# Masking attention scores on VectorE instead of TensorE in a one-core MoE, latent attention, MoE block

## The chip, the cores and the metric

One core of one Trainium2 chip. The metric is the device time of one execution in microseconds (us); lower is better. Numbers with a decimal point are us unless another unit stands beside them.

## The reference

`x` has 2 sequences of 512 tokens with 256 features. The layer is `x = x + 0.5 ffn(norm(x))`, `x = x + attn(norm(x))`, `x = x + 0.5 ffn(norm(x))`. The `ffn` routes each token to 2 of 12 experts with a capacity; the change does not touch it. The attention has 16 heads, whose keys and values come from 64 latents a token:

```python
latents = x @ W_down.T
q = (x @ W_q.T)                     # 16 heads of 128
k, v = latents @ W_uk.T, latents @ W_uv.T
scores = q k^T / sqrt(128)          # per sequence and head, 512 x 512
scores = where(causal, scores, -inf)
ctx = softmax(scores) @ v
return ctx @ W_o.T
```

## The kernel before

Weights are folded first, so that the attention works on the 64 latents: `queries` gives two heads' queries in latent space (128 rows), `scores` multiplies them with the latents, `context` multiplies probabilities with the latents and a column of ones, which sums each row. Most operands are split in a high and a low 16-bit half, whose products TensorE adds up.

Eight pairs of heads follow each other, pair `i` having two heads. A head's causal score blocks (for each of 2 sequences, 4 query blocks `q` of 128 tokens with `q + 1` key blocks) are packed into 5 units that fill a PSUM bank of 512 columns each: `HEAD_UNITS` (lines 61 and 62) lists for each unit its parts (sequence, query block, first column). Units 0, 2 and 3 have two parts (384 and 128, 256 and 256, 384 and 128 columns), units 1 and 4 one of 512. A pair has 10 units. The queues are written by hand, one list for each engine, with semaphores between; seven pairs run in a loop `for j in 1..10: attention_step(i, j)`, the eighth without queries for a next pair. What one unit goes through:

1. TensorE, `scores` (line 1145): high and low latents, then, for each part, a matmul of `identb` and `maskneg` that adds -1e30 above the diagonal (line 1164).
2. VectorE, `row_max` (line 817): a negated maximum of each row into `nmax`; one reduction for 512 columns (line 823), two for 384 and 128 (line 827).
3. ScalarE, `exponent` (line 569): `prob = exp(score + nmax)`, one instruction for each part.
4. TensorE, `transposes` (line 1167): four 128x128 blocks.
5. ScalarE, `split` (line 578): cast to the high half `pT_hi`; VectorE, `split` (line 830): the rest, `pT_lo`.
6. TensorE, `context` (line 1175): waits for `pTlo_ready` of its unit.

The engines run these on different units at the same time. In step j, TensorE does `queries` (only j = 1 and 3, for the next pair's first and second 512 tokens), scores of unit j + 4, contexts of unit j, transposes of unit j + 2. VectorE takes contexts if unit j - 1 closed a sequence (`take_context`, line 835: a reciprocal of the sums, line 840, and a copy, line 841), then splits unit j + 1, then the maximum of unit j + 4, then, in j = 1 and 3, the low half of the queries (line 814). ScalarE does the exponentials of unit j + 3, in j = 1 and 3 the high half of the queries (line 566), then the cast of unit j + 2 (line 580). Contexts of the first sequence are complete after a head's third unit, of the second after its fifth, so they are taken in steps 3 and 5 and in 8 and 10. GpSimd divides them by the sums (`divide_context`, line 425) and splits the result. The sync engine (SP) moves query halves with four DMAs for each 512 tokens, once `u_lo` says that both halves are there (line 322).

## Time and profile before

| | us |
|---|---|
| median of 3 runs | 241.64 (241.52 to 241.77) |
| the profiled execution | 241.79 |
| its span, first to last instruction | 240.0 |
| TensorE busy | 232.4 |
| VectorE busy | 201.8 |
| ScalarE busy | 165.2 |
| GpSimd busy | 85.6 |

Outside the span lie 1.8 us of the execution. The granted TensorE clock is 1.00 of full speed, the higher level of 2.4 GHz, throughout. In the rows below PE is TensorE, PEld its weight loads, DVE VectorE, ACT ScalarE, POOL GpSimd, SPq the queue of the sync engine. A row's duration runs from an instruction's start to its end; instructions of one engine overlap at their edges, so the distance between two starts can be shorter than a row.

### The profile page before, as it was taken

Reading aid. Unit: us, or ns where it says so; the run is one execution under the profiler, and the core shown is the slowest. Engines: PE = TensorE matmul, PEld = TensorE weight load, DVE = VectorE, ACT = ScalarE, POOL = GpSimd, SP = SyncE. Lnnn points to the kernel's source line nnn. Section 1 sums busy time; section 2 is a strip of 40 time slices with the busy share of each in tenths; the row PEclk is TensorE's granted clock in tenths of the full one; section 3 lists DMA queues with packets and bytes.
Section 4 is the critical chain, followed back from the end, with each engine's and each line's share of the span. In section 5 each row is a group of like instructions: output and inputs, shape, how many; then the busy total and the mean of one; then the engine's idle time right before and its main releaser. Section 6 shows DMA issues by size and latency. Waiting matters only on the chain.

```text
span 240.0 us, 7215 instructions
## 1 busy us (share of the span) xinstructions
PE 232.4 (97%) x2620; PEld 175.4 (73%) x2620; DVE 201.8 (84%) x480; ACT 165.2 (69%) x320; POOL 85.6 (36%) x140
## 2 busy tenths in 40 slices
PE   8799999998999999999999999999999999999995
PEld 2455469846679788787887786887888888864474
DVE  3988789988899999899899999998999547368793
ACT  2667873885788889879798888887988400354660
POOL 8342775090024344345334343543255000300320
PEclk9999999999999999999999999999999999999999
DMA  6999963003021034142160250241504240000005
GB/s 214 242 384 330 203 154 87 4 0 87 3 55 38 3 77 98 32 99 44 44 131 0 66 109 21 73 83 44 116 15 90 44 46 0 3 0 3 0 1 175
DMA packets 43128, 19.30 MB, mean 80 GB/s; under 512 B 33820, under 2 KB 42856, under 8 KB 42856
## 3 DMA queue, kind: packets, MB, share of 16 engines
q1 hardware_dynamic: 41912, 17.91, 31.5%
q10 hardware_dynamic: 1200, 1.18, 1.5%
q8 instruction: 10, 0.16, 0.3%
q14 instruction: 6, 0.05, 0.1%
HBM read 7.55 MB, written 1.05 MB: 36 GB/s over the span
## 4 chain that ended last, share of the span: by engine, by line
PE 81%; DVE 9%; ACT 5%; DMA 2%; issue 1%; SPq 1%; DVEq 0%
PE bank L1172 15%; PE bank L981 12%; PE bank L1253 9%; PE bank L932 8%; PE bank L1162 7%; PE bank L1163 7%; PE bank L1185 4%; PE bank L1186 4%; PE bank L1187 4%; PE bank L1089 3%; PE bank L1164 3%; DMA X<-in_L_attn_x_dram 2%; DVE X L765 1%; PE bank L939 1%; DVE st L656 1%
## 5 line engine op out<-in xcount | busy, mean ns | idle before, releaser
L574 ACT ACTIVATE prob<-bank,nmax 128x384 f32<-128x384 f32 (+3 forms) x128 | 62.3, 527 | 10.8 <-DVE nmax L823 7.6
L832 DVE TENSOR_TENSOR pT_lo<-bank,pT_hi 128x512 f16<-128x512 f32 x80 | 54.7, 683 | 2.6 <-ACT pT_hi L580 1.8
L580 ACT CAST pT_hi<-bank 128x512 f16<-128x512 f32 x80 | 46.8, 586 | 10.2 <-PE bank L1172 9.8
L1172 PE MATMUL bank<-ident,prob 128*128 128x128 f32 x320 | 50.5, 280 | 0.6 <-ACT prob L574 0.6
L430 POOL TENSOR_TENSOR cst<-craw,rsum 128x256 f32<-128x256 f32 x30 | 18.4, 614 | 70.7 <-DVE craw L841 70.7
L1162 PE MATMUL bank<-latT_hi,wqo 128*128 128x384 bf16 (+3 forms) x128 | 38.2, 299 | 0.5 <-DMA wqo<-stage 0.5
L1185 PE MATMUL bank<-lat,pT_hi 128*128 128x65 bf16 x320 | 37.7, 193 | 0.3 <-DVE pT_lo L832 0.3
L1186 PE MATMUL bank<-lat,pT_hi 128*128 128x64 bf16 x320 | 37.9, 195 | 0.0
L1187 PE MATMUL bank<-lat,pT_lo 128*128 128x65 bf16 x320 | 37.5, 192 | 0.0
L1163 PE MATMUL bank<-latT_lo,wqo 128*128 128x384 bf16 (+3 forms) x128 | 36.6, 299 | 0.0
L823 DVE TENSOR_REDUCE nmax<-bank 128x1 f32<-128x512 f32 (+1 forms) x48 | 32.7, 682 | 1.9 <-PE bank L1164 1.9
L1172 PEld LDWEIGHTS bank<-ident,prob 128*128 128x128 f32 x320 | 33.6, 141 | 0.7 <-issue 0.7
L1185 PEld LDWEIGHTS bank<-lat,pT_hi 128*128 128x128 f16 x320 | 30.1, 96 | 5.3 <-issue 0.8
L1187 PEld LDWEIGHTS bank<-lat,pT_lo 128*128 128x128 f16 x320 | 30.2, 100 | 0.0
L1186 PEld LDWEIGHTS bank<-lat,pT_hi 128*128 128x128 f16 x320 | 30.0, 97 | 0.0
L1164 PE MATMUL bank<-maskneg,identb 128*128 128x128 bf16 x128 | 26.4, 219 | 0.0
L827 DVE TENSOR_REDUCE nmax<-bank 128x1 f32<-128x384 f32 x64 | 23.9, 414 | 2.3 <-PE bank L1164 2.3
L436 POOL TENSOR_TENSOR ffn_buf<-cst,woT_buf 128x256 f32 (+1 forms) x30 | 20.2, 672 | 5.7 <-POOL woT_buf L434 5.6
L1253 PE MATMUL bank<-Nv_hi,cT 128*128 128x256 bf16 x128 | 21.9, 273 | 0.0
L1253 PE MATMUL bank<-Nv_lo,cT 128*128 128x256 bf16 x64 | 17.4, 273 | 0.0
L1164 PEld LDWEIGHTS bank<-maskneg,identb 128*128 128x128 bf16 x128 | 12.5, 98 | 6.2
L1162 PEld LDWEIGHTS bank<-latT_hi,wqo 128*128 (+1 forms) x128 | 12.5, 98 | 4.4 <-issue 0.5
(179 smaller groups left out, 466.2 us busy)
## 6 DMA issues: line engine op xcount, KB each, us to landing
wqo<-stage SPq DMA_DIRECT2D x64, 64.0 KB, 2.0
wqo<-in_L_attn_W_o_dram SPq DMA_DIRECT2D x2, 1024.0 KB, 6.5
wqo<-in_L_attn_W_q_dram SPq DMA_DIRECT2D x1, 2048.0 KB, 14.0
out_dram<-X SPq DMA_DIRECT2D x8, 128.0 KB, 1.8
X<-in_L_attn_x_dram ACTq DMA_DIRECT2D x1, 512.0 KB, 7.0
cT<-in_L_attn_W_uk_dram SPq DMA_DIRECT2D x1, 512.0 KB, 15.7
cT<-in_L_attn_W_uv_dram SPq DMA_DIRECT2D x1, 512.0 KB, 11.2
cT<-in_L_ffn_w_dram SPq DMA_DIRECT2D x1, 384.0 KB, 4.9
```

What stands on the lines that cost most here:

```text
L574: last = nc.scalar.activation(prob[:, u % 2, cols], bank[SCORE_BANK[u]][:, cols], ACT.Exp, bias=nmax[:, u, n:n + 1])
L580: nc.scalar.copy(pT_hi[:, j % 2, :], bank[3 + j % 2][:, :]).then_inc(pThi_ready, 1)
L823: last = nc.vector.tensor_reduce(nmax[:, u, 0:len(parts)], src[:, :].rearrange("p (a n) -> p a n", a=len(parts)), AX.X, ALU.max, negate=True)
L832: nc.vector.tensor_tensor(pT_lo[:, j % 2, :], bank[3 + j % 2][:, :], pT_hi[:, j % 2, :], ALU.subtract).then_inc(pTlo_ready, 1)
L1162: mm(dst[:, cols], queries_of, latT_hi[:, keys], start=True, stop=False)
L1163: mm(dst[:, cols], queries_of, latT_lo[:, keys], start=False, stop=False)
L1164: last = mm(dst[:, cols][:, P * q:], identb[:, :], maskneg[:, :], start=False, stop=True)
L1172: last = nc.tensor.transpose(bank[3 + j % 2][:, blk(k)], prob[:, j % 2, blk(k)], ident[:, :])
L1185: mm(dst, p_hi, lat[:, n, 0:LAT + 1], start=(k == 0), stop=False)
L1186: mm(dst[:, 0:LAT], p_hi, lat[:, n, LAT + 1:2 * LAT + 1], start=False, stop=False)
L1187: last = mm(dst, p_lo, lat[:, n, 0:LAT + 1], start=False, stop=(k == q))
L1253: last = mm(bank[OUT_BANK[n]][:, 0:D], cT[:, i, part, n, :], Nv[w][:, i, :], start=(i == 0 and (part, w) == TERMS[0]), stop=(i == NP - 1 a ...
```

## The change

TensorE no longer adds the mask. `maskneg` becomes 512 columns wide, zeros but for the last 128, and VectorE's maximum becomes one instruction for each part that adds the mask, negates, writes the masked scores back to the bank and keeps the minimum. The exponentials then take `scale=-1`. VectorE gives up the second half of the queries' split: ScalarE copies the bank to `u_raw`, GpSimd makes both halves from it, and TensorE's ninth unit of scores waits for that copy only (`u_taken`). ScalarE also copies the second sequence's contexts, sums included; VectorE copies the first sequence's, and inverts all sums of a head in one instruction (`invert_sums`). The sync engine sends the high half of the queries before the low one is there. VectorE's and GpSimd's loops over the pairs are written out.

```diff
-        maskneg = sb("maskneg", [P, P], BF16)
+        maskneg = sb("maskneg", [P, SB * P], BF16)
...
-                    sp.wait_ge(u_lo, i * 2 + (t + 1))
-                    for side in range(2):
-                        for part in range(2):
+                    for part, ready in enumerate((u_hi, u_lo)):
+                        sp.wait_ge(ready, i * 2 + (t + 1))
+                        for side in range(2):
...
+            def split_second_queries(i):
+                pool.wait_ge(u_moved[1], i * 64)
+                pool.wait_ge(u_taken, i)
+                nc.gpsimd.tensor_copy(stage[:, 0, tokens(1)], u_raw[:, :]).then_inc(u_hi, 1)
+                pool.wait_ge(u_hi, i * 2 + 2)
+                nc.gpsimd.tensor_tensor(stage[:, 1, tokens(1)], u_raw[:, :], stage[:, 0, tokens(1)], ALU.subtract).then_inc(u_lo, 1)
...
+            def take_queries(i):
...
+                act.wait_ge(u_lo, i * 2)
+                act.wait_ge(u_ps, i * 2 + 2)
+                nc.scalar.copy(u_raw[:, :], bank[7][:, :]).then_inc(u_taken, 1)
...
-                                                bias=nmax[:, u, n:n + 1])
+                                                bias=nmax[:, u, n:n + 1], scale=-1.0)
...
+            def take_second_context(i, side):
...
+                src = bank[6][:, 0:SB * (LAT + 1)].rearrange("p (q l) -> p q l", q=SB)
+                act.wait_ge(clo_ready, i * (2 * B) + (side * B + B))
+                act.wait_ge(ctx_ps, i * (2 * B) + (side * B + B))
+                nc.scalar.copy(craw[:, 1, :, :], src).then_inc(ctx_free, 1)
...
             def attention_step(i, j, queries=True):
+                side, unit = divmod(j - 1, HU)
                 if not beyond(i, j + 3):
                     exponent(i, j + 3)
-                if queries and j in (1, 3):
-                    split_queries(i + 1, j // 2)
+                if j and unit == LAST_UNIT[1]:
+                    take_second_context(i, side)
+                if queries and j == 1:
+                    split_queries(i + 1, 0)
+                if queries and j == 3:
+                    take_queries(i + 1)
...
-                if len({q for _, q, _ in parts}) == 1:
-                    last = nc.vector.tensor_reduce(nmax[:, u, 0:len(parts)], src[:, :].rearrange("p (a n) -> p a n", a=len(parts)),
-                                                   AX.X, ALU.max, negate=True)
-                else:
-                    for n, (b, q, at) in enumerate(parts):
-                        last = nc.vector.tensor_reduce(nmax[:, u, n:n + 1], src[:, at:at + P * (q + 1)], AX.X, ALU.max, negate=True)
+                for n, (b, q, at) in enumerate(parts):
...
+                    last = nc.vector.tensor_tensor_reduce(
+                        out=src[:, at:at + P * (q + 1)], in0=src[:, at:at + P * (q + 1)], in1=maskneg[:, SEQ - P * (q + 1):SEQ],
+                        scale=-1.0, scalar=FAR, op0=ALU.add, op1=ALU.min, accum_out=nmax[:, u, n:n + 1])
...
-                nc.vector.reciprocal(rsum[:, b, :], src[:, :, LAT]).then_inc(rsum_ready, 1)
-                nc.vector.tensor_copy(craw[:, b, :, :], src[:, :, 0:LAT]).then_inc(ctx_free, 1)
+                nc.vector.tensor_copy(craw[:, b, :, :], src).then_inc(ctx_free, 1)
+
+            def invert_sums(i, side):
+
+                dve.wait_ge(ctx_free, i * (2 * B) + (side * B + 2 * B))
+                nc.vector.reciprocal(rsum[:, :, :], craw[:, :, :, LAT]).then_inc(rsum_ready, B)
...
-                if queries and j in (1, 3):
-                    split_queries(i + 1, j // 2)
+                if queries and j == 1:
+                    split_queries(i + 1, 0)
+                if j and unit == LAST_UNIT[-1]:
+                    invert_sums(i, side)
...
-                        pe.wait_ge(u_lo, i * 2 + 4)
+                        pe.wait_ge(u_taken, i + 1)
...
-                    mm(dst[:, cols], queries_of, latT_lo[:, keys], start=False, stop=False)
-                    last = mm(dst[:, cols][:, P * q:], identb[:, :], maskneg[:, :], start=False, stop=True)
+                    last = mm(dst[:, cols], queries_of, latT_lo[:, keys], start=False, stop=True)
```

VectorE's queue in steps 3 to 5, before: the steps begin with the copy of a context, or with the split (`pT_lo`), and the query split of step 3 stands after the maximum of unit 7 (`nmax 128x2`).

```order
L823 TENSOR_REDUCE nmax<-bank 128x2
L832 TENSOR_TENSOR pT_lo<-bank,pT_hi 128x512
L819 REGISTER_ALU
L827 TENSOR_REDUCE nmax<-bank 128x1 x2
L838 REGISTER_ALU
L840 RECIPROCAL rsum<-bank 128x4
L841 COPY craw<-bank 128x256
L832 TENSOR_TENSOR pT_lo<-bank,pT_hi 128x512
L819 REGISTER_ALU
L823 TENSOR_REDUCE nmax<-bank 128x1
```

The same place now, from the maximum of unit 7 (two parts of 256 columns) to the inversion at the end of step 5; ISA with `maskneg` is the masked maximum.

```order
L854 ISA bank,nmax<-bank,maskneg 128x256
L854 ISA nmax 128x1
L861 TENSOR_TENSOR pT_lo<-bank,pT_hi 128x512
L854 ISA bank,nmax<-bank,maskneg 128x384
L854 ISA nmax 128x1
L854 ISA bank,nmax<-bank,maskneg 128x128
L854 ISA nmax 128x1
L861 TENSOR_TENSOR pT_lo<-bank,pT_hi 128x512
L854 ISA bank,nmax<-bank,maskneg 128x512
L854 ISA nmax 128x1
L874 RECIPROCAL rsum<-craw 128x8
```

Each masked maximum has a 128x1 instruction behind it, and step 5's copy has left VectorE; its reciprocal stands behind the maximum of unit 9.

ScalarE's queue in steps 4 to 6 now, from the exponentials of unit 7 (`prob`, two parts) on.

```order
L591 ACTIVATE prob<-bank,nmax 128x256
L597 CAST pT_hi<-bank 128x512 [waits pT_ps]
L588 REGISTER_ALU
L591 ACTIVATE prob<-bank,nmax 128x384 [waits max_ready]
L591 ACTIVATE prob<-bank,nmax 128x128
L602 ISA
L604 COPY craw<-bank 128x260 [waits ctx_ps,clo_ready]
L597 CAST pT_hi<-bank 128x512 [waits pT_ps]
L588 REGISTER_ALU
L591 ACTIVATE prob<-bank,nmax 128x512 [waits max_ready]
```

The copy of the contexts stands between the exponentials of unit 8 and the cast of unit 7, where nothing stood before.

## Rows read from the trace of the kernel before

**Rows 1.** The page: busy us of each engine, share of the span, instructions.

```profile
PE 232.4 (97%) x2620; PEld 175.4 (73%) x2620; DVE 201.8 (84%) x480; ACT 165.2 (69%) x320; POOL 85.6 (36%) x140
```

**Rows 2.** One pair: us, busy PE, PEld, DVE, ACT, POOL, clock, DMA.

```profile
98.58:114.79 16.21, 16.21 (x223) 13.15 (x221) 15.44 (x36) 13.85 (x28) 6.74 (x12) 1.00 0.29 65
```

**Rows 3.** The chain in order of time: start, us, what; L1172 transposes, L932 queries.

```profile
100.03 1.29 PE bank L932 x6
...
102.24 0.47 PE bank L1172 x4
...
103.63 0.47 PE bank L1172 x4
...
104.95 0.47 PE bank L1172 x4
...
109.05 0.47 PE bank L1172 x4
...
167.12 0.47 PE bank L1172 x4
...
182.27 0.47 PE bank L1172 x4
```

**Rows 4.** The timeline of VectorE: start, us, engine, line, operation, [idle before].

```profile
4.58 0.75 DVE L650 BATCH_NORM_STATS2 st<-X 128x6 f32<-128x256 f32 x2 [3.07 <-DMA X<-in_L_attn_x_dram]
...
103.36 0.69 DVE L832 TENSOR_TENSOR pT_lo<-bank,pT_hi 128x512 f16<-128x512 f32 x1 [0.17 <-ACT pT_hi L580]
...
109.15 0.68 DVE L832 TENSOR_TENSOR pT_lo<-bank,pT_hi 128x512 f16<-128x512 f32 x1
...
110.94 0.74 DVE L827 TENSOR_REDUCE nmax<-bank 128x1 f32<-128x384 f32 x2
...
111.60 0.17 DVE L840 RECIPROCAL rsum<-bank 128x4 f32<-128x4 f32 x1
...
111.69 0.39 DVE L841 COPY craw<-bank 128x256 f32<-128x256 f32 x1
...
112.00 0.68 DVE L832 TENSOR_TENSOR pT_lo<-bank,pT_hi 128x512 f16<-128x512 f32 x1
...
112.60 0.68 DVE L823 TENSOR_REDUCE nmax<-bank 128x1 f32<-128x512 f32 x1
```

**Rows 5.** The timeline of ScalarE; same columns.

```profile
101.36 0.59 ACT L566 CAST stage<-bank 128x512 bf16<-128x512 f32 x1
...
102.75 0.59 ACT L580 CAST pT_hi<-bank 128x512 f16<-128x512 f32 x1 [0.80 <-PE bank L1172]
...
111.19 0.59 ACT L580 CAST pT_hi<-bank 128x512 f16<-128x512 f32 x1
...
111.72 0.84 ACT L574 ACTIVATE prob<-bank,nmax 128x384 f32<-128x384 f32 x2
```

**Rows 6.** The timeline of TensorE at the masks, L1164; same columns.

```profile
109.91 0.19 PE L1185 MATMUL bank<-lat,pT_hi 128*128 128x65 bf16 x1
...
113.69 0.22 PE L1164 MATMUL bank<-maskneg,identb 128*128 128x128 bf16 x1
...
113.75 0.22 PE L1162 MATMUL bank<-latT_hi,wqo 128*128 128x128 bf16 x1
```

**Rows 7.** The page: the group of the mask matmuls, busy us, mean ns.

```profile
L1164 PE MATMUL bank<-maskneg,identb 128*128 128x128 bf16 x128 | 26.4, 219 | 0.0
```

**Rows 8.** Groups by shape, ScalarE: a 256-element cast from a bank.

```profile
L521 ACT CAST w2T_hi<-bank 128x256 bf16<-128x256 f32 x1 | 0.4, 376 | 0.0
```

**Rows 9.** Groups by shape, GpSimd.

```profile
L434 POOL CAST woT_buf<-cst 128x256 f32 x28 | 11.1, 398 | 4.6 <-POOL cst L430 4.6
...
L402 POOL TENSOR_TENSOR cT<-ffn_buf,cT 128x512 bf16<-128x512 f32 x6 | 6.9, 1162 | 19.8 <-ACT cT L485 19.8
```

**Rows 10.** The page: the query DMAs; KB each, us to landing.

```profile
wqo<-stage SPq DMA_DIRECT2D x64, 64.0 KB, 2.0
```

**Rows 11.** One line, the query DMAs, L325: ns to issue one, min/median/max.

```profile
L325 SPq DMA_DIRECT2D wqo<-stage x64: 461/597/774, 53.0 to 169.9; - x64
```

More of the change, by code:

```diff
@@ L58, in bass_macaron_moe_mla_moe @@
     HUGE = 1.5e38
+    FAR = 3.4e38
     HEAD_UNITS = [[(0, 2, 0), (0, 0, 3 * P)], [(0, 3, 0)], [(0, 1, 0), (1, 1, 2 * P)],
@@ L178, in bass_macaron_moe_mla_moe @@
         stage = sb("stage", [P, 2, T], BF16)
+        u_raw = sb("u_raw", [P, HALF], F32)
         prob = sb("prob", [P, 2, SEQ], F32)
@@ L183, in bass_macaron_moe_mla_moe @@
         rsum = sb("rsum", [P, B, SB], F32)
-        craw = sb("craw", [P, B, SB, LAT], F32)
+        craw = sb("craw", [P, B, SB, LAT + 1], F32)
         cst = sb("cst", [P, B, SB, LAT], F32)
@@ L242, in bass_macaron_moe_mla_moe @@
         u_ps = sem("u_ps")
+        u_taken = sem("u_taken")
         u_hi = sem("u_hi")
@@ L358, in _ @@
                                     base=0, pattern=[[1, P]], channel_multiplier=-1)
-            nc.gpsimd.affine_select(out=maskneg[:, :], in_=maskneg[:, :], compare_op=ALU.is_ge, fill=-1e30,
+            nc.gpsimd.affine_select(out=maskneg[:, SEQ - P:SEQ], in_=maskneg[:, SEQ - P:SEQ], compare_op=ALU.is_ge, fill=-1e30,
                                     base=0, pattern=[[-1, P]], channel_multiplier=1)
@@ L429, in divide_context @@
                     pool.wait_ge(ctx_free, i * (2 * B) + (side * B + B + b + 1))
-                    nc.gpsimd.tensor_tensor(cst[:, b, :, :], craw[:, b, :, :],
+                    nc.gpsimd.tensor_tensor(cst[:, b, :, :], craw[:, b, :, 0:LAT],
                                             rsum[:, b, :].unsqueeze(2).to_broadcast([P, SB, LAT]), ALU.mult).then_inc(cst_ready, 1)
@@ L436, in divide_context @@
                     nc.gpsimd.tensor_tensor(lo, cst[:, b, :, :], hi, ALU.subtract).then_inc(clo_ready, 1)
-            with pool.Fori(0, NP - 1) as i:
+            def split_second_queries(i):
[4 more added lines that the diff above has]
+                nc.gpsimd.tensor_tensor(stage[:, 1, tokens(1)], u_raw[:, :], stage[:, 0, tokens(1)], ALU.subtract).then_inc(u_lo, 1)
+            for i in range(NP - 1):
+                split_second_queries(i + 1)
                 for side in range(2):
@@ L818, in row_max @@
                 u = j % UNITS
+                dve.wait_ge(const_step, 2)
                 dve.wait_ge(s_ps, i * UNITS + (j + 1))
@@ L854, in attention_step @@
                 side, unit = divmod(j - 1, HU)
-                if j and unit in LAST_UNIT:
-                    take_context(i, side, LAST_UNIT.index(unit))
+                if j and unit == LAST_UNIT[0]:
+                    take_context(i, side, 0)
                 if not beyond(i, j + 1):
@@ L888, in _ @@
             attention_step(0, 0)
-            with dve.Fori(0, NP - 1) as i:
+            for i in range(NP - 1):
                 for j in range(1, UNITS + 1):
```

## The prediction

> **What bounds the kernel now.** I went from the page to one pair of heads, and from there to single rows. The busy shares say that TensorE is at 97% and VectorE at 84% over the whole span [rows 1]. The table by stretches then gives one pass of the attention loop: 16.21 us, TensorE busy throughout, VectorE 15.44, ScalarE 13.85, GpSimd 6.74 [rows 2]. A busy TensorE need not be a TensorE at its limit, so the chain in order of time comes next [rows 3]. It shows the transposes that close each step. Steps without queries follow each other by 1.39 us (a unit of two parts, 102.24 to 103.63) or 1.32 us (of one, 103.63 to 104.95), and the steps j = 1 and j = 3 have 1.29 us of query matmuls on top. The chain stays on TensorE there: it is the bound.
>
> The second thing to see is how little room VectorE has beside it. From 103.36, where ScalarE's cast of 102.75 has just ended, until after 112.60 VectorE has next to no idle time [rows 4, 5]. Its low half of unit 9 ends at 109.15 + 0.68 = 109.83, and TensorE's first context matmul of that unit starts at 109.91 [rows 4, 6]: 0.08 us to spare. So two engines are balanced, and a gain on TensorE counts only as far as VectorE follows.
>
> **What the change takes from TensorE.** 128 mask matmuls go. Their group reads 26.4 us, 219 ns each [rows 7], but these records overlap: the matmul behind the one of 113.69 starts at 113.75 [rows 6]. The price is the distance, 0.055 us as a mean of this and of the two step lengths above (1.39 against 1.32). That is 16 x 0.055 = 0.87 us a pair and 7.0 us for eight pairs, if nothing else holds TensorE. A step without queries falls to 1.275 us, and the step's context matmuls begin 0.28 us after the step does: before, 109.91 less 109.52 (109.05 + 0.47) is 0.39, of which 0.11 were two masks [rows 3, 6].
>
> **What it does to VectorE.** Slots from start to start [rows 4]: 512 elements 0.60 (112.00 to 112.60), a pair of 384 and 128 elements 0.66 (110.94 to 111.60), a reciprocal 0.09, a copy of 256 elements 0.31. So one more instruction at equal elements costs 0.06. The masked maximum streams the same elements as the reduction, from the same bank, with a second source; the split, which also reads a bank and one tile, has the same 0.68 us row, so I keep the slots. New is that each masked maximum is followed by a 128x1 instruction that writes its result: 16 more a pair. No row of before shows one. Below, it costs nothing; above, it waits for the end of the row in front (0.08 past the slot) and takes a whole short row, 0.17: 0.25 us. I take 0.06, the price of one more instruction, to which it is nearest in kind; the reciprocal's 0.09 lies close by. A maximum in two parts then takes 0.66 + 2 x 0.06 = 0.78 and one in one part 0.66. Unit 2, one reduction before, becomes two parts.
>
> A rule of the Trainium skill speaks against the change here. "VectorE: DVE Perf Modes", section "Two Vector instructions with no wait between them", says that an operation which also writes out its accumulator is two instructions; no run yet shows what the second costs. "Vector Engine (DVE) Microarchitecture Reference", section 5.2, has about 75 ns of fixed cost an instruction, programs of several micro-operations included, where the rows give 60; by 75 the sum below would end some 0.8 us higher.
>
> Gone from VectorE in each pair are one query split (0.60), two copies (0.62) and two of four reciprocals (0.18): 1.40. Added are 16 reads (0.96) and two more instructions (0.12). Over a pair it ends lighter by about 0.3 us. But the query split leaves step 3, where VectorE waited anyway (its next split starts 0.02 us behind ScalarE's cast of 102.75 [rows 4, 5]), and the reads fall on every step.
>
> **What it does to ScalarE.** The copy of the second query half is as long as the cast that it replaces. New is the copy of the second sequence's contexts, in steps 5 and 10, between the exponentials and the cast. A 256-element cast from a bank has a row of 376 ns [rows 8]; a 512-element one has a row of 0.59 and a slot of 0.53 (111.19 to 111.72 [rows 5]), so the copy's slot is 0.33. This is on a path: the end of a maximum releases the exponentials 0.12 later (111.60 to 111.72), these take 0.73 in two parts (111.72 to 112.45), then comes the copy 0.33, then the cast 0.59, then 0.02 to VectorE. So VectorE's split of unit 7 cannot start before 0.12 + 0.73 + 0.33 + 0.59 + 0.02 = 1.79 us after its maximum of unit 8, while its own work between is 0.60 + 0.66 = 1.26 and the inversion 0.09. Behind the waiting split stands its next maximum.
>
> **The sum.** T0 is the end of step 3's transposes (102.24 + 0.47 = 102.71). VectorE starts unit 5 at T0 + 0.65 as before, and steps 4 to 8 take 1.38, 1.79 (by ScalarE), 1.38, 1.58 (one part and the remaining copy, 0.32) and 1.38. The low half is ready 0.71 after the start (a 0.68 row and 0.03 for the signal); TensorE wants unit k at T0 + 1.275 (k - 4) + 0.28:
>
> | unit | split starts | ready | wanted | late in all |
> |---|---|---|---|---|
> | 6 | 2.03 | 2.74 | 2.83 | 0 |
> | 7 | 3.82 | 4.53 | 4.11 | 0.42 |
> | 8 | 5.20 | 5.91 | 5.38 | 0.53 |
> | 9 | 6.78 | 7.49 | 6.66 | 0.83 |
> | 10 | 8.16 | 8.87 | 7.93 | 0.94 |
>
> At unit 11 the query matmuls cover VectorE again. A pair takes 16.21 - 0.87 + 0.94 = 16.28 us: **+0.07**, and over the six distances from the first pair's T0 to the seventh's +0.4. After that T0 (167.12 + 0.47 = 167.59) the last pair has no queries to catch up in. The same bookkeeping, with splits of units 11 to 15 at T0 + 9.63, 11.33, 12.71, 14.29 and 15.67, has the low half of unit 15 ready at T0 + 16.38; before, its context matmuls began at 182.27 + 0.47 + 0.39 = 183.13, T0 + 15.54 [rows 3]. That is **+0.8**, which I carry to the end. Ahead of the first T0 as many reads come as masks go, 0.06 against 0.055 each: 0.
>
> The rest at nothing, with its cover. The inversion wants ScalarE's copy, which ends as VectorE's maximum of unit 9 does; if not, it adds to the same wait. GpSimd gets one cast and one subtraction of 512 elements a pair: 1.16 us for the second, and at most 0.80 for the first, twice the row of 256 elements [rows 9]. It starts when the query copy is done: the cast in its place ended at 101.36 + 0.59, 0.76 before T0 [rows 5], and I allow 0.4 for a later start. It then ends, with the signals between, by T0 + 1.9. Two DMAs of the low part take 0.6 us each to issue and land 2.0 later [rows 10, 11], by T0 + 5.1; TensorE wants them in step 8, at T0 + 4 x 1.275 + 0.53 = 5.6. The cover is 0.5 us or more. Dividing contexts waits for the inversion at T0 + 3.4 and needs some 2 us for the first sequence; VectorE's next copy comes at T0 + 6.5. The wider mask is GpSimd work in the first 5 us, beside a load that VectorE waits for until 4.58 [rows 4].
>
> So +0.4 + 0.8 = +1.2 us on the profiled execution's 241.79, 243.0, and on the median of 241.64, 0.15 lower, **242.8**. For the read price between 0.03 and 0.09 it is 241.2 to 244.5.
>
> **Rivals.**
> - **The cover holds and TensorE stays the bound.** All 7.0 us are gained: 234.6. For it: over a whole pair VectorE would need some 14.7 us, less than TensorE's 15.3. Against it: 0.08 us of room at unit 9, and no queries in eight steps of ten. Chance 0.10.
> - **The read costs nothing**, hidden in the maximum in front. ScalarE's copy still holds unit 7, units 9 and 10 are late by 0.52, a pair takes 15.86 and the last pair loses nothing: 6 x -0.35 = -2.1, 239.5. It decides below a price of 0.03, where the sum falls under -0.5. For it: the read takes no input. Against it: every short row here has a slot of its own. Chance 0.22.
> - **The read waits for the maximum to end**, 0.15 instead of 0.06. Seven reads lie on the path to unit 10: 0.63 more a pair, 16.91; fourteen on that to unit 15. 6 x 0.70 + 0.8 + 1.3 = +6.3, 247.9. For it: the read needs the last element's result. Against it: the split, too, follows a reduction at 0.60, before the row's end. Chance 0.20.
> - **The second query half comes late**, because GpSimd is more than 0.5 us behind the times above; if it is 0.5 beyond the cover, TensorE waits that long in step 8 of seven pairs: +3.5 on top, 246.3. For it: GpSimd issues in order, with the divisions in the same queue. Against it: it has 9.5 us free a pair. Chance 0.05.
> - The forecast, VectorE and ScalarE taking TensorE's place in the steps without queries: 0.43.
>
> **How the numbers follow.** A measurement of this kernel can tell 0.2%, 0.5 us. Faster holds the first two rivals but 0.02, and 0.03 of the forecast: 0.33. Same is 0.12 of the forecast and 0.03 at the edges of others: 0.15. Slower is the rest, 0.52. The range runs from 238.4, a little below the free read, to 248.0, the waiting read; it leaves out the first rival and reads dearer than that, 0.17 together.
>
> **What would show it.** Right: pairs near 16.3 us; TensorE idle before context matmuls, released by VectorE's low half, none in the steps with queries; VectorE idle before the split of units 7 and 12, released by ScalarE's cast behind the copy; 128x1 rows on VectorE with slots near 0.06. Wrong: pairs near 15.3 with TensorE unbroken (cover held), 128x1 rows without a slot of their own, or masked maxima with other slots than 0.60.

## The result and the profile after

The changed kernel takes **242.61 us** (242.48 to 244.00, 13 runs) against 241.65 for the kernel before in the same series: ratio 1.0038, 95% interval 1.0023 to 1.0053. It is slower by 1.0 us. The prediction had 242.8, slower by 1.2, in a range of 238.4 to 248.0.

The page of the profiled execution after, busy us and instructions (before: [rows 1]), and the groups of the masked maximum, its read, and the context matmuls' weight loads:

```profile
PE 228.7 (95%) x2492; PEld 166.8 (69%) x2492; DVE 199.7 (83%) x587; ACT 165.9 (69%) x335; POOL 97.7 (41%) x154
...
L854 DVE CUSTOM_DVE_ANT_0 bank<-bank,maskneg 128x384 f32<-128x384 f32 (+3 forms) x128 | 60.7, 506 | 2.1 <-PE bank L1199 2.0
...
L1220 PEld LDWEIGHTS bank<-lat,pT_hi 128*128 128x128 f16 x320 | 30.0, 96 | 17.5 <-issue 13.6
...
L854 DVE DVE_READ_ACCUMULATOR2_ANT nmax<- 128x1 f32 x128 | 18.1, 141 | 0.0
```

TensorE has 128 instructions fewer and is 3.7 us less busy, yet the span grew from 240.0 to 240.9. VectorE has 107 instructions more, although the reads of one column alone are 128 (others went), and is 2.1 us less busy. So both engines that shared the bound do less, and the kernel is slower.

The table by stretches shows it on the pair that answers to [rows 2], columns as there:

```profile
98.03:114.30 16.27, 15.83 (x206) 12.05 (x206) 15.04 (x48) 13.90 (x31) 8.43 (x15) 1.00 0.32 65
```

The pair takes 16.27 us against 16.21, and TensorE is no longer busy throughout: what the masks gave back, 0.87 us at the forecast's price, went into waits. VectorE's timeline of that pair, from the low half of unit 5 on (start, us, engine, line, operation, idle before; compare [rows 4]):

```profile
103.00 0.69 DVE L861 TENSOR_TENSOR pT_lo<-bank,pT_hi 128x512 f16<-128x512 f32 x1 [0.48 <-ACT pT_hi L597]
103.61 0.56 DVE L854 CUSTOM_DVE_ANT_0 bank<-bank,maskneg 128x384 f32<-128x384 f32 x1
104.08 0.14 DVE L854 DVE_READ_ACCUMULATOR2_ANT nmax<- 128x1 f32 x1
104.08 0.33 DVE L854 CUSTOM_DVE_ANT_0 bank<-bank,maskneg 128x128 f32<-128x128 f32 x1
104.33 0.14 DVE L854 DVE_READ_ACCUMULATOR2_ANT nmax<- 128x1 f32 x1
104.33 0.69 DVE L861 TENSOR_TENSOR pT_lo<-bank,pT_hi 128x512 f16<-128x512 f32 x1
104.93 0.69 DVE L854 CUSTOM_DVE_ANT_0 bank<-bank,maskneg 128x512 f32<-128x512 f32 x1
105.54 0.14 DVE L854 DVE_READ_ACCUMULATOR2_ANT nmax<- 128x1 f32 x1
105.71 0.20 DVE L874 RECIPROCAL rsum<-craw 128x8 f32<-128x8 f32 x1
106.13 0.69 DVE L861 TENSOR_TENSOR pT_lo<-bank,pT_hi 128x512 f16<-128x512 f32 x1 [0.21 <-ACT pT_hi L597]
...
108.06 0.69 DVE L854 CUSTOM_DVE_ANT_0 bank<-bank,maskneg 128x512 f32<-128x512 f32 x1
108.67 0.14 DVE L854 DVE_READ_ACCUMULATOR2_ANT nmax<- 128x1 f32 x1
108.67 0.42 DVE L869 COPY craw<-bank 128x260 f32<-128x260 f32 x1
109.01 0.68 DVE L861 TENSOR_TENSOR pT_lo<-bank,pT_hi 128x512 f16<-128x512 f32 x1
```

The read's row starts where the next instruction's row starts, except where that one waits. So it is priced from starts alone: the two-part maximum takes 104.33 - 103.61 = 0.72, the one-part maximum 108.67 - 108.06 = 0.61. The low half of unit 7 waits at 106.13 for ScalarE's cast. ScalarE's timeline says why: the context copy stands between exponentials and cast, as forecast.

```profile
104.50 0.84 ACT L591 ACTIVATE prob<-bank,nmax 128x384 f32<-128x384 f32 x2 [0.27 <-DVE nmax L854]
105.23 0.38 ACT L604 COPY craw<-bank 128x260 f32<-128x260 f32 x1
105.49 0.61 ACT L597 CAST pT_hi<-bank 128x512 f16<-128x512 f32 x1
```

TensorE's first context matmuls of units 6, 7, 9 and 10 then start at (timeline of L1220):

```profile
105.16 0.19 PE L1220 MATMUL bank<-lat,pT_hi 128*128 128x65 bf16 x1
...
106.97 0.19 PE L1220 MATMUL bank<-lat,pT_hi 128*128 128x65 bf16 x1 [0.37 <-DVE pT_lo L861]
...
109.74 0.20 PE L1220 MATMUL bank<-lat,pT_hi 128*128 128x65 bf16 x1
...
111.16 0.19 PE L1220 MATMUL bank<-lat,pT_hi 128*128 128x65 bf16 x1
```

T0 of this pair is the end of step 3's transposes in the chain,

```profile
101.87 0.48 PE bank L1207 x4
```

that is 102.35, so they stand at T0 + 2.81, 4.62, 7.39 and 8.81. Against the "wanted" column of the prediction they are late by 0, 0.51, 0.73 and 0.88; forecast were 0, 0.42, 0.83 and 0.94.

For comparing kernels one mark serves: VectorE's low half of unit 5, the first after T0, in the first, second, seventh and eighth pair, and the last low half of all. After, those of the first, second, seventh and eighth pair are

```profile
70.29 0.69 DVE L861 TENSOR_TENSOR pT_lo<-bank,pT_hi 128x512 f16<-128x512 f32 x1 [0.47 <-ACT pT_hi L597]
...
86.73 0.69 DVE L861 TENSOR_TENSOR pT_lo<-bank,pT_hi 128x512 f16<-128x512 f32 x1 [0.48 <-ACT pT_hi L597]
...
168.14 0.69 DVE L861 TENSOR_TENSOR pT_lo<-bank,pT_hi 128x512 f16<-128x512 f32 x1 [0.48 <-ACT pT_hi L597]
...
182.79 0.68 DVE L861 TENSOR_TENSOR pT_lo<-bank,pT_hi 128x512 f16<-128x512 f32 x1
```

and five pairs lie between the second and the seventh, (168.14 - 86.73) / 5 = 16.28 each. The table reads the others alike, each ratio against the runs of before of its own series (medians 241.65 to 241.77); "tail" is from the seventh pair's mark to the last low half of the attention, fourteen units further, with no query matmuls among them (the last of these start at 165.8, before that mark).

| kernel | median | ratio to before, 95% | pair | tail |
|---|---|---|---|---|
| before | 241.65 | | 16.22 | 19.29 |
| after | 242.61 | 1.0038 [1.0023, 1.0053] | 16.28 | 20.26 |
| e1 queries back | 242.73 | 1.0054 [1.0035, 1.0073] | 16.31 | 20.26 |
| e2 before, no mask anywhere | 239.46 | 0.9918 [0.9905, 0.9930] | 15.92 | 19.27 |
| e3 copy behind cast | 242.56 | 1.0037 [1.0024, 1.0050] | 16.18 | 20.63 |
| e4 contexts back | 241.03 | 0.9977 [0.9967, 0.9987] | 16.09 | 19.83 |
| e5 masked maximum alone | 242.41 | 1.0034 [1.0020, 1.0048] | 16.23 | 19.95 |
| e6 after, plain maximum, no mask anywhere | 239.61 | 0.9910 [0.9897, 0.9923] | 15.93 | 19.51 |
| e7 e3, last inversion early | 241.76 | 1.0003 [0.9994, 1.0012] | 16.20 | 19.93 |
| e8 e4, mixed mask | 239.92 | 0.9927 [0.9914, 0.9939] | 15.97 | 19.63 |
| e9 two-part masks by TensorE | **239.20** | 0.9893 [0.9847, 0.9938] | 15.89 | 19.42 |
| e10 all masks by TensorE | 241.07 | 0.9966 [0.9945, 0.9988] | 16.21 | 19.12 |
| e11 both halves sent together | 243.60 | 1.0082 [1.0050, 1.0114] | 16.29 | 20.26 |
| e12 four inversions | 241.84 | 0.9995 [0.9981, 1.0010] | 16.23 | 19.96 |

Some executions of e9 and e11, the profiled ones among them, show a mean granted clock of 0.91 in the first 20 us (e9: 239.16 to 239.21 without it, e11: 243.23 to 243.60), so their heads are not compared row by row here.

### The profile page after: what moved, and what is told of

Same layout as the page of the kernel before. It is cut to its first block, busy times and chain, and to the rows that moved or that the text cites. A ratio compares the mean times of both kernels' runs of the same rounds, so it can differ in the third digit from the quotient of the medians.

```text
span 240.9 us, 6971 instructions
## 1 busy us (share of the span) xinstructions
PE 228.7 (95%) x2492; PEld 166.8 (69%) x2492; DVE 199.7 (83%) x587; ACT 165.9 (69%) x335; POOL 97.7 (41%) x154
## 4 chain that ended last, share of the span: by engine, by line
PE 60%; DVE 19%; ACT 9%; issue 8%; DMA 2%; ACTq 0%; DVEq 0%
PE bank L1017 12%; PE bank L968 11%; PE bank L1288 8%; PE bank L1207 8%; DVE bank L854 6%; ACT pT_hi L597 4%; PE bank L1125 3%; PE bank L1220 3%; DVE pT_lo L861 3%; PE bank L1198 3%; PE bank L1199 3%; DMA cT<-in_L_ffn_w_dram 2%; ACT prob L591 2%; PE bank L1221 2%; PE bank L1222 2%
## 5 line engine op out<-in xcount | busy, mean ns | idle before, releaser
L854 DVE CUSTOM_DVE_ANT_0 bank<-bank,maskneg 128x384 f32<-128x384 f32 (+3 forms) x128 | 60.7, 506 | 2.1 <-PE bank L1199 2.0
L597 ACT CAST pT_hi<-bank 128x512 f16<-128x512 f32 x80 | 47.5, 594 | 8.1 <-PE bank L1207 8.1
L1220 PEld LDWEIGHTS bank<-lat,pT_hi 128*128 128x128 f16 x320 | 30.0, 96 | 17.5 <-issue 13.6
L1220 PE MATMUL bank<-lat,pT_hi 128*128 128x65 bf16 x320 | 37.7, 193 | 4.4 <-DVE pT_lo L861 3.9
L1198 PE MATMUL bank<-latT_hi,wqo 128*128 128x384 bf16 (+3 forms) x128 | 37.2, 299 | 0.0
L1199 PE MATMUL bank<-latT_lo,wqo 128*128 128x384 bf16 (+3 forms) x128 | 34.0, 299 | 0.0
L439 POOL TENSOR_TENSOR ffn_buf<-cst,woT_buf 128x256 bf16<-128x256 f32 x30 | 20.2, 673 | 2.4
L854 DVE DVE_READ_ACCUMULATOR2_ANT nmax<- 128x1 f32 x128 | 18.1, 141 | 0.0
L1199 PEld LDWEIGHTS bank<-latT_lo,wqo 128*128 (+1 forms) x128 | 12.5, 98 | 4.6
L405 POOL TENSOR_TENSOR cT<-ffn_buf,cT 128x512 bf16<-128x512 f32 x6 | 6.9, 1164 | 19.8 <-ACT cT L496 19.8
```

Source lines behind the costliest of these rows:

```text
L597: nc.scalar.copy(pT_hi[:, j % 2, :], bank[3 + j % 2][:, :]).then_inc(pThi_ready, 1)
L854: last = nc.vector.tensor_tensor_reduce(out=src[:, at:at + P * (q + 1)], in0=src[:, at:at + P * (q + 1)], in1=maskneg[:, SEQ - P * (q + 1) ...
L1198: mm(dst[:, cols], queries_of, latT_hi[:, keys], start=True, stop=False)
L1199: last = mm(dst[:, cols], queries_of, latT_lo[:, keys], start=False, stop=True)
L1220: mm(dst, p_hi, lat[:, n, 0:LAT + 1], start=(k == 0), stop=False)
```

## The experiments

**e1: is VectorE's total the bound?** The second query half goes back to ScalarE and VectorE.

```diff
-                split_second_queries(i + 1)
...
-                if queries and j == 1:
-                    split_queries(i + 1, 0)
-                if queries and j == 3:
-                    take_queries(i + 1)
+                if queries and j in (1, 3):
+                    split_queries(i + 1, j // 2)
...
-                        pe.wait_ge(u_taken, i + 1)
+                        pe.wait_ge(u_lo, i * 2 + 4)
```

> The changed kernel (242.61 us) with the second query half cast by ScalarE and subtracted by VectorE again, in step 3, and nothing for GpSimd to split. Theory A (VectorE is late only in the steps without queries, and the split of 0.60 us fits into step 3, where TensorE multiplies queries): a pair 16.27 to 16.35, the whole 242.6 to 243.2. Rival B (VectorE's total of work sets the pace): 0.60 us on each of seven pairs, +4.2, 246.8. Rival C (GpSimd's split was late and held TensorE in step 8): faster than 242.2, and TensorE's idle time before the scores of step 8 gone.

It takes 242.73, 0.12 more, as theory A has it. The 0.60 us more on VectorE in each of seven pairs cost nothing that can be told from noise. In step 3 its next low half waits for ScalarE's cast anyway (after, the mark's row has 0.48 idle in front of it); the query split goes into that idle time.

```profile
102.44 0.69 DVE L840 TENSOR_TENSOR stage<-bank,stage 128x512 bf16<-128x512 f32 x1
103.06 0.69 DVE L858 TENSOR_TENSOR pT_lo<-bank,pT_hi 128x512 f16<-128x512 f32 x1
```

So this part of the change relieves VectorE where it was not short.

**e2: what are the masks worth on TensorE?**

```diff
-                    mm(dst[:, cols], queries_of, latT_lo[:, keys], start=False, stop=False)
-                    last = mm(dst[:, cols][:, P * q:], identb[:, :], maskneg[:, :], start=False, stop=True)
+                    last = mm(dst[:, cols], queries_of, latT_lo[:, keys], start=False, stop=True)
```

> The kernel before (241.65 us) without the 128 mask matmuls: the causal mask is left out, all else is as before; VectorE takes plain maxima. Theory A (TensorE gains 0.87 us a pair, and VectorE, with its copies and its query split but no reads, lets about a third of it through): a pair near 15.9, 239.4, between 238.6 and 240.2, VectorE's low half ending the waits of the context matmuls. Rival B (TensorE alone is the bound): 7.0 us less, 234.6, a pair of 15.3 with TensorE unbroken. Rival C (VectorE is the bound already): 241.4 to 241.8.

It takes 239.46, theory A to the tenth. Of 7.0 us of matmul starts that vanish, 2.2 come through, and the pair is 0.30 shorter instead of 0.87. In the table of waits for 98.0 to 114.3 TensorE's loads now wait for VectorE's low half, which they did not before; 0.9 us more of their idle time has no releaser in the table.

```profile
PEld bank L1184 <- DVE pT_lo L832: 0.5, 2, 0.3
```

**e3: the copy on ScalarE's path.** The copy moves behind the cast, the inversion behind the low half of the next step.

```diff
-                if j and unit == LAST_UNIT[1]:
-                    take_second_context(i, side)
...
                 if not beyond(i, j + 2):
                     split(i, j + 2)
+                if j and unit == LAST_UNIT[1]:
+                    take_second_context(i, side)
```

> The changed kernel (242.61 us) with ScalarE's copy of the second sequence's contexts behind its cast instead of in front, and VectorE's inversion one step later. Theory A (the copy lies on the path from the maximum of unit 8 to the split of unit 7): the split of unit 7 starts 0.4 to 0.6 us earlier after the transposes of step 3, later units gain 0.15 to 0.25 of it, in all 0.8 to 1.8 us less, 240.8 to 241.8. Rival B (the copy is hidden, VectorE's own work sets all later splits): 242.4 to 242.8. Rival C (the copy now delays the next exponentials instead): 242.8 or more, with ScalarE's exponentials behind the copy.

It takes 242.56, rival B by its time, but not by its reason. The pairs did gain, 0.10 each. Against more of it stands a new wait: TensorE's next contexts need the bank that the later copy empties. The table of waits for 98.0 to 114.3 (waiter, releaser, us in total, times, longest) has

```profile
PEld bank L1222 <- ACT craw L604: 0.6, 1, 0.6
```

And of what the pairs gained, some 0.5 us, the tail lost 0.4: 20.63 against 20.26. Its timeline shows VectorE idle in front of the last inversions, waiting for GpSimd:

```profile
185.53 0.19 DVE L874 RECIPROCAL rsum<-craw 128x8 f32<-128x8 f32 x1
186.27 0.69 DVE L861 TENSOR_TENSOR pT_lo<-bank,pT_hi 128x512 f16<-128x512 f32 x1 [0.54 <-ACT pT_hi L597]
187.66 0.18 DVE L881 RECIPROCAL rsum<-bank 128x4 f32<-128x4 f32 x1 [0.70 <-POOL ffn_buf L439]
```

The one inversion comes at 185.53, GpSimd divides the first sequence only after it, and `normalise_last` may not overwrite `rsum` before GpSimd is done.

**e7: is that the tail?** e3, with the first sequence inverted at its copy in the last pair alone.

```diff
+                if b == 0 and i == NP - 1:
+                    nc.vector.reciprocal(rsum[:, b, :], src[:, :, LAT]).then_inc(rsum_ready, 1)
                 nc.vector.tensor_copy(craw[:, b, :, :], src).then_inc(ctx_free, 1)
...
-                nc.vector.reciprocal(rsum[:, :, :], craw[:, :, :, LAT]).then_inc(rsum_ready, B)
+                first = 1 if i == NP - 1 else 0
+                nc.vector.reciprocal(rsum[:, first:, :], craw[:, first:, :, LAT]).then_inc(rsum_ready, B - first)
```

> The kernel with ScalarE's copy behind the cast (242.56 us), and in the last pair alone the first sequence's sums inverted with their copy, as before the change, so that GpSimd can divide them at once. Theory A (that kernel gained 0.5 us in the pairs and lost it at the end, where the one inversion holds GpSimd's division and that holds VectorE's last normalisation for 0.70 us): 0.5 to 0.8 us less, 241.8 to 242.1, VectorE's idle 0.70 us before its last inversions gone. Rival B (TensorE or ScalarE holds the last normalisation as well): 242.3 to 242.7.

It takes 241.76, 0.80 less: theory A, 0.04 beyond its interval. The same inversion has no idle time in front of it now:

```profile
187.01 0.17 DVE L884 RECIPROCAL rsum<-bank 128x4 f32<-128x4 f32 x1
```

In the changed kernel itself GpSimd's low part ends at 187.64, when VectorE is free at 187.58 (a low half of 186.98 and its slot of 0.60): the two chains end nearly together, and mending this one alone would give back some 0.1 (an estimate; no run does only this).

**e4: the copy off ScalarE.** Both contexts are copied by VectorE again; one inversion stays.

```diff
-                if j and unit == LAST_UNIT[1]:
-                    take_second_context(i, side)
...
-                if j and unit == LAST_UNIT[0]:
-                    take_context(i, side, 0)
+                if j and unit in LAST_UNIT:
+                    take_context(i, side, LAST_UNIT.index(unit))
```

> The changed kernel (242.61 us) with both sequences' contexts copied by VectorE again (0.32 us each, twice a pair), and one inversion a head. Theory A (ScalarE's copy holds VectorE by about as much as the copy costs VectorE itself): within 0.5 us of the changed kernel or up to 1.0 faster, 241.6 to 242.9, VectorE's wait for ScalarE's cast before the split of unit 7 gone. Rival B (VectorE's total of work sets the pace): 0.64 us on each of seven pairs, +4.5, 247.1.

It takes 241.03, 1.58 less than after: beyond what theory A allowed, and faster than the kernel before. VectorE does 0.34 us more per copy, and its low half of unit 7 starts earlier in the pair:

```profile
103.08 0.69 DVE L859 TENSOR_TENSOR pT_lo<-bank,pT_hi 128x512 f16<-128x512 f32 x1 [0.47 <-ACT pT_hi L597]
...
104.41 0.42 DVE L867 COPY craw<-bank 128x260 f32<-128x260 f32 x1
104.75 0.68 DVE L859 TENSOR_TENSOR pT_lo<-bank,pT_hi 128x512 f16<-128x512 f32 x1
...
106.06 0.65 DVE L859 TENSOR_TENSOR pT_lo<-bank,pT_hi 128x512 f16<-128x512 f32 x1
```

From unit 5 to unit 7 it takes 106.06 - 103.08 = 2.98; after, 106.13 - 103.00 = 3.13. The wait for ScalarE's cast in front of unit 7 is gone. The copy costs more on ScalarE, the engine with more idle time, since there it stands in a chain that VectorE waits for.

**e5: the masked maximum by itself.** Before, with L1164 gone and the masked maximum in `row_max`; nothing else of the change, and VectorE's loop over pairs written out.

```diff
-                if len({q for _, q, _ in parts}) == 1:
-                    last = nc.vector.tensor_reduce(nmax[:, u, 0:len(parts)], src[:, :].rearrange("p (a n) -> p a n", a=len(parts)),
-                                                   AX.X, ALU.max, negate=True)
...
+                    last = nc.vector.tensor_tensor_reduce(
+                        out=src[:, at:at + P * (q + 1)], in0=src[:, at:at + P * (q + 1)], in1=maskneg[:, SEQ - P * (q + 1):SEQ],
+                        scale=-1.0, scalar=FAR, op0=ALU.add, op1=ALU.min, accum_out=nmax[:, u, n:n + 1])
```

> The kernel before (241.65 us) with the mask in VectorE's maxima and no mask matmuls, and nothing else of the change: queries, context copies and four inversions a pair stay where they were. Theory A (the query split was under cover, ScalarE's copy costs 1.6 us and the extra inversions 0.09 each; a two-part masked maximum takes 0.72 us, a one-part one 0.61): between the run without masks (239.46) and the changed kernel, a pair 16.15 to 16.25, the whole 241.3 to 242.3. Rival B (an accumulator read costs 0.06 us, as the prediction had it): a pair 16.4 or more, 243.0 to 244.5. Rival C (the move of the query split and of the copies was what let the masked maxima in, VectorE's total sets the pace): 0.6 us and more on each pair, 246 or more.

It takes 242.41, 0.1 above theory A's interval and 0.6 under rival B's. Against e2 the masked maximum costs 2.95 us, more than the 2.2 that the missing masks bring.

**e6: the same price in the changed kernel.** `row_max` of before in the changed kernel, with the causal mask left out.

> The changed kernel (242.61 us) with plain maxima as before and no mask anywhere: the causal mask is left out, the rest of the change stays. Theory A (a read costs 0.03 us in a two-part maximum and 0.01 in a one-part one, the second part of unit 2 0.06 more; about 0.3 us in the steps without queries): 0.2 to 0.3 us less a pair and 0.3 to 0.5 in the last pair, 240.6, between 239.8 and 241.2. Rival B (0.06 us a read): 0.6 us a pair and 0.8 at the end, 238.0 or less. Rival C (the masked maxima cost nothing more than plain ones): 242.4 to 242.8.

It takes 239.61, 3.0 less: 0.2 under theory A's interval and 1.6 above rival B's. It is the 2.95 of e5 again, and here VectorE's loop is written out on both sides, so the loop is not what costs. The slots say where it lies: two plain parts take 0.67, the two parts of 256 in one reduction 0.60:

```profile
102.78 0.75 DVE L857 TENSOR_REDUCE nmax<-bank 128x1 f32<-128x384 f32 x2
103.45 0.69 DVE L862 TENSOR_TENSOR pT_lo<-bank,pT_hi 128x512 f16<-128x512 f32 x1
...
108.59 0.68 DVE L853 TENSOR_REDUCE nmax<-bank 128x2 f32<-128x512 f32 x1
109.19 0.68 DVE L862 TENSOR_TENSOR pT_lo<-bank,pT_hi 128x512 f16<-128x512 f32 x1
```

Masked, all two-part maxima take 0.72. That is 0.05 a unit, 0.12 where one reduction took both parts, 0.01 for one part. Small prices; the 0.75 us shorter tail shows how they add up where no queries give VectorE time to catch up.

**e12: the inversions.** e4 with `reciprocal` at each copy, as before.

```diff
+                nc.vector.reciprocal(rsum[:, b, :], src[:, :, LAT]).then_inc(rsum_ready, 1)
                 nc.vector.tensor_copy(craw[:, b, :, :], src).then_inc(ctx_free, 1)
...
-                if j and unit == LAST_UNIT[-1]:
-                    invert_sums(i, side)
```

> The kernel with both contexts copied by VectorE (241.03 us) with each sequence's sums inverted at its copy again, four inversions a pair of 0.09 us for two of 0.11. Theory A (of the four, three fall into steps without queries and VectorE sets the pace there): 0.05 to 0.1 us more a pair, up to 0.1 back at the end, 241.4, between 241.2 and 241.7. Rival B (the inversions lie under cover): 240.9 to 241.1. Rival C (all that lies between this kernel and the one with masked maxima alone, 242.41, is the inversions): 242.2 to 242.5.

It takes 241.84, 0.81 more, a little over theory A: 0.14 a pair and 0.13 in the tail. Inverting both sequences at once is a part of the change that pays.

**e11: the head.** SyncE sends both parts of a query half when the low part is there.

```diff
-                    for part, ready in enumerate((u_hi, u_lo)):
-                        sp.wait_ge(ready, i * 2 + (t + 1))
-                        for side in range(2):
+                    sp.wait_ge(u_lo, i * 2 + (t + 1))
+                    for side in range(2):
+                        for part in range(2):
```

> The changed kernel (242.61 us) with SyncE's query DMAs as before the change: both parts of a query half are sent when the low part is ready, not the high part as soon as it is ready. Theory A (the head's gain of 0.4 us, which the prediction had at nothing, is this: the first eight query DMAs start 0.7 us earlier, and TensorE no longer waits 0.5 us for them before the first scores; in the loop the transfers are under cover): the first pair 0.4 us later, the pairs as they were, 243.0, between 242.9 and 243.2. Rival B (the head's gain comes from the masks that TensorE no longer multiplies): 242.5 to 242.7. Rival C (the loop needs the early high part, since GpSimd's low part is late): 0.3 us and more on each pair, 245.

It takes 243.23 to 243.60, 0.6 to 1.0 more than after: theory A by its kind, but 0.03 to 0.4 beyond its interval, and no row here accounts for the excess. The pair and the tail did not move. The chain of e11 goes through SyncE's queue and the DMA to the first scores, as that of the kernel before does; that of the changed kernel does not. And the table of waits for 50 to 62 us has TensorE waiting for the transfers, which that of the changed kernel has not.

```profile
54.28 0.50 SPq L328
...
56.10 2.05 DMA wqo<-stage
...
58.29 0.32 PE bank L1198
```

```profile
PE bank L1198 <- DMA wqo<-stage: 0.4, 1, 0.4
```

**e8, e9, e10: which masks to move.** e8 is e4 with unit 2's mask on TensorE and a plain reduction for it, and e7's early inversion. e9 does the same for units 0, 2, 3 and 8, e10 for all units.

```diff
+                if u in MASKED_BY_PE:
+                    if len({q for _, q, _ in parts}) == 1:
+                        last = nc.vector.tensor_reduce(nmax[:, u, 0:len(parts)], src[:, :].rearrange("p (a n) -> p a n", a=len(parts)),
+                                                       AX.X, ALU.max, negate=True)
...
-                                                bias=nmax[:, u, n:n + 1], scale=-1.0)
+                                                bias=nmax[:, u, n:n + 1], scale=1.0 if u in MASKED_BY_PE else -1.0)
...
+                    if u in MASKED_BY_PE:
+                        last = mm(dst[:, cols][:, P * q:], identb[:, :], maskneg[:, SEQ - P:SEQ], start=False, stop=True)
```

> The kernel with both contexts copied by VectorE (241.03 us), with two more edits: the mask of unit 2 (two parts of 256) goes back to TensorE, its maximum is one plain reduction again, and in the last pair the first sequence's sums are inverted with their copy. Theory A (VectorE sets the pace in step 8, where the two-part masked maximum takes 0.72 us against 0.60 for the one reduction; TensorE, which waits there, takes two mask matmuls of 0.055 under cover): 0.08 to 0.12 us less a pair and 0.1 to 0.2 at the end, 240.2, between 239.9 and 240.6. Rival B (TensorE pays the masks in full and VectorE's gain ends in another wait): 240.9 to 241.6.

> The mixed kernel (239.92 us), with the masks of three more two-part units (0, 3 and 8) back on TensorE and plain maxima for them: VectorE masks units 1, 4, 5, 6, 7, TensorE the two-part units whose maxima fall into steps without queries. Theory A (VectorE still sets the pace there; a plain two-part maximum takes 0.67 us against 0.72, and TensorE's 0.11 more a unit fits into what it waits, about 0.5 us a pair): 0.05 to 0.15 us less a pair, 239.2, between 238.8 and 239.6. Rival B (the two engines are in balance already, TensorE's 0.3 us a pair comes back in full): 240.2 to 242.0.

> The same kernel with all masks on TensorE and plain maxima throughout: what is left of the change is the second query half split by GpSimd and one inversion for both sequences, with the contexts copied by VectorE as before. Theory A (TensorE is the bound as in the kernel before, so what is taken from VectorE buys nothing by itself): pairs of 16.2 us, 241.2 to 241.8. Rival B (what is taken from VectorE is worth what it was worth beside masked maxima, 1.4 us): 240.0 to 240.6.

e8 takes 239.92 and e9 239.20, both theory A; e9 is 2.5 us under the kernel before and 3.4 under the changed one. Two-part masks are cheap on TensorE, which waits in those steps, and dear on VectorE, which does not. e10 takes 241.07, between its theories. Its pairs are those of the kernel before, 16.21, as theory A had it: with all masks on TensorE relief of VectorE buys nothing per pair. The 0.6 us that it gained lies outside: its mark in the first pair comes 0.4 earlier (70.41 against 70.81, e11's effect) and its tail is 0.17 shorter.

**The books.** Each step is a difference of two medians:

| step | runs | us |
|---|---|---|
| masks off TensorE | e2 - before | -2.19 |
| masked maxima on VectorE | e5 - e2 | +2.95 |
| queries: GpSimd's half, early sending | e12 - e5 | -0.57 |
| one inversion for two sequences | e4 - e12 | -0.81 |
| second contexts copied by ScalarE | after - e4 | +1.58 |
| sum | after - before | +0.96 |

The third line is the early sending: the first mark of e5 stands at 70.83 and that of e12 at 70.31, while their pairs and tails are alike (16.23 and 16.23, 19.95 and 19.96). By e1, GpSimd's half is worth nothing.

```profile
70.83 0.69 DVE L833 TENSOR_TENSOR pT_lo<-bank,pT_hi 128x512 f16<-128x512 f32 x1
...
70.31 0.69 DVE L859 TENSOR_TENSOR pT_lo<-bank,pT_hi 128x512 f16<-128x512 f32 x1 [0.47 <-ACT pT_hi L597]
```

## Why the prediction was right, and where it was right by luck

**The mechanism** held: TensorE gives the bound to VectorE and ScalarE in the steps without queries. TensorE waits for low halves at units 7, 9 and 10; VectorE waits for ScalarE's cast at unit 7; from unit 10's load (111.12) until 119.00, over the steps with queries, TensorE's loads wait for nothing. Runs e2 and e6 rule out the rival in which the cover holds: without any masked maximum on VectorE 2.0 to 2.2 of the 7.0 us come through. The waiting read is ruled out by the slots, the late second query half by e1.

**The price of a mask on TensorE**, 0.055, does not follow from the two distances that the prediction names, 0.06 and 0.07. It came out about right: where nothing holds them, transposes after follow each other by 1.27,

```profile
102.99 0.63 PE L1207 MATMUL bank<-ident,prob 128*128 128x128 f32 x4
...
104.26 0.63 PE L1207 MATMUL bank<-ident,prob 128*128 128x128 f32 x4
...
105.53 0.63 PE L1207 MATMUL bank<-ident,prob 128*128 128x128 f32 x4
```

0.05 less than before where one mask went and 0.12 less where two did. That is 0.92 a pair, where the forecast had 0.87.

**The pair**: forecast 16.28, measured 16.28; six distances +0.4, measured (168.14 - 70.29) - (168.24 - 70.81) = +0.42, with the marks of the first and the seventh pair. That this agrees so closely is luck, as two of its terms were off and cancelled. The price of a read, 0.06, was too high: a masked two-part maximum takes 0.72 and not 0.78, a one-part one 0.61 and not 0.66. So the low half of unit 10 starts at T0 + 7.98 and not 8.16. Left out was TensorE's start: the "ready" column has 0.71 from the start of a low half to the first context matmul; where TensorE waits, it is 0.84 (106.13 to 106.97), 0.73 (109.01 to 109.74) and 0.83. (So the 0.08 us behind the low half of unit 9 before, read there as room, is no more than this start takes.) With the slots alone unit 10 would be late by 7.98 + 0.71 - 7.93 = 0.76, with the start as well by 0.88, as measured. The price of a read by itself would have led to the rival in which it costs nothing, 239.5; its condition, a price under 0.03, came true (0.01 in one part, 0.025 a read in two), and by the prediction's own working such a price meant less than 241.2. The time did not follow, as that rival had neither the start nor the 0.05 to 0.12 more of two-part units.

The Trainium skill, "VectorE: DVE Perf Modes", section "Two Vector instructions with no wait between them", says that an operation which also writes out its accumulator is two instructions; the trace agrees, with 128 rows of 141 ns each, but their cost in slots is 0.01 to 0.03. The Trainium skill's 75 ns of fixed cost an instruction, in "Vector Engine (DVE) Microarchitecture Reference", section 5.2, would have given a larger sum; the trace does not bear it out for the read.

**ScalarE's copy** was forecast at 1.79 from unit 6 to unit 7 and took 106.13 - 104.33 = 1.80; here too two terms cancelled, a copy of 105.49 - 105.23 = 0.26 for 0.33 and a release of the exponentials of 104.50 - 104.33 = 0.17 for 0.12. What the sum did not say is how much the whole edit costs: the +0.07 a pair was a balance of a large gain and a large loss, and e4 shows 1.58 us of loss in this copy alone.

**The head**, forecast at 0, gained 0.5 (first mark 70.29 against 70.81). What failed is not the balance of reads and masks there: e5 has both and its first mark is that of before (70.83 against 70.81). What failed is that nothing else was counted. SyncE's new order was described in the change and priced nowhere: TensorE waited 0.5 us for those transfers before, by the table of waits of the kernel before for 50 to 62 us,

```profile
PE bank L1162 <- DMA wqo<-stage: 0.5, 1, 0.5
```

and e11 puts that, and some more, back. The first and the eighth mark of the kernel before, for this and the next sum, are

```profile
70.81 0.69 DVE L832 TENSOR_TENSOR pT_lo<-bank,pT_hi 128x512 f16<-128x512 f32 x1 [0.17 <-ACT pT_hi L580]
...
182.19 0.68 DVE L832 TENSOR_TENSOR pT_lo<-bank,pT_hi 128x512 f16<-128x512 f32 x1
```

**The tail**, forecast at +0.8, measured 20.26 - 19.29 = +0.97. The prediction carried unit 15's delay to the end. By the marks its low half comes (182.79 - 168.14) - (182.19 - 168.24) = 0.70 later, and the four units behind it, which the prediction did not count, add 0.27. A second chain, GpSimd's division behind the one inversion, which the prediction had under cover, ends 0.1 later still (e3, e7).

Together -0.52 + 0.42 + 0.97 = +0.87, the span's 0.9. What remains open is the 0.1 between that and the medians, within the runs' spread.

## What to carry to other kernels

Where two engines alternate as the bound, cost an edit in the steps where the bound is, not in the total: 0.60 us a pair taken from VectorE in a covered step was worth nothing, while two inversions fewer a pair, mostly in uncovered steps, were worth 0.14 us a pair and 0.8 in all. So divide such work by step, as e9 does with the masks, instead of moving all of it. And price every line of a change, the order of its DMA issues too.

## What the runs showed of the hardware

A masked maximum of 512 columns, with two sources and a write back to the bank, takes the slot of a plain reduction to 0.01 us (0.61 against 0.60), and the read of its accumulator, a row of 141 ns, runs beside the next instruction. Where TensorE waits, the weight load is not ahead of the wait: the low half of unit 7 ends at 106.13 + 0.69 = 106.82, and TensorE's load starts at 106.93.

```profile
106.93 0.10 PEld L1220 LDWEIGHTS bank<-lat,pT_hi 128*128 128x128 f16 x1 [0.83 <-issue]
```

So up to 0.13 us more than the prediction's 0.03 for a signal pass between VectorE and the first context matmul. Whether the engine or the program sets this is open: `context` waits for `pTlo_ready` in front of the load and of its first two matmuls, which need only the high half, and no run moves that wait.
